# A decoder layer with expert-choice routing: x1 of the last batch ahead of x2 in the draining turns, constant matmuls between the steps of the search, casts moved to ScalarE

**Profile.** One profiled execution on the slowest core, in us unless ns is written; L12 is line 12 of the kernel. 1 busy time (PEld: TensorE's weight loads), 2 busy tenths in 40 slices (PEclk: granted clock), 3 DMA queues, 4 the chain that ended last, 5 costly groups with the idle time before them and its releaser, 6 DMA issues.

```text
span 347.3 us, 7282 instructions
## 1 busy us (share of the span) xinstructions
PE 281.4 (81%) x2319; PEld 218.8 (63%) x2319; DVE 261.5 (75%) x735; ACT 198.8 (57%) x525; POOL 169.9 (49%) x245
## 2 busy tenths in 40 slices
PE   2667999999999999999987521137999999999992
PEld 2333667666667666676765311113599999999992
DVE  1855889999999999999976338776367887788761
ACT  2232456666666756667544226560297779777960
POOL 4234466766666676666554300001427545745243
PEclk9967999999999999999999655555899999999998
DMA  7999100121111011122010010000146869777422
GB/s 219 277 281 367 41 15 21 36 56 53 54 53 33 21 54 54 54 56 55 18 38 16 14 40 1 1 0 4 52 148 159 271 191 261 195 244 217 94 26 28
DMA packets 23448, 33.18 MB, mean 96 GB/s; under 512 B 2440, under 2 KB 18572, under 8 KB 23308
## 3 DMA queue, kind: packets, MB, share of 16 engines
q1 hardware_dynamic: 20572, 29.08, 27.8%
q0 software_dynamic: 2848, 3.75, 6.3%
HBM read 27.26 MB, written 5.56 MB: 95 GB/s over the span
## 4 chain that ended last, share of the span: by engine, by line
PE 72%; DVE 15%; issue 3%; ACT 3%; DMA 2%; POOL 2%; POOLq 1%; SPq 0%; ACTq 0%; DVEq 0%
PE mm L708 9%; PE mm L774 6%; PE mm L754 5%; PE tp L623 5%; PE mm L899 4%; PE sc L721 4%; PE sc L885 4%; PE sc L887 4%; PE sc L886 4%; PE mm L901 4%; PE mm L900 4%; PE sc L681 4%; PE mm L745 3%; DVE hits L1218 3%; PE mm L783 3%
## 5 line engine op out<-in xcount | busy, mean ns | idle before, releaser
L485 POOL DMA_INDIRECT out<-yo,idx x16 | 33.2, 2076 | 41.1 <-DVE yo L1309 38.9
L471 POOL DMA_INDIRECT xg<-rows,idx x16 | 19.9, 1243 | 47.0 <-DVE idx L1280 38.8
L423 POOL TENSOR_SCALAR spread<-mv 112x1 f32<-112x1 f32 x48 | 14.0, 292 | 50.0 <-DVE mv L993 48.5
L708 PE MATMUL mm<-wqkv,xnT 128*112 128x512 f32 x64 | 34.7, 669 | 2.7 <-ACT xnT L510 2.7
L899 PE MATMUL mm<-w_hi,h_hi 128*112 128x256 f32 x128 | 36.5, 286 | 0.0
L1092 DVE TENSOR_TENSOR sm<-sc,tab 112x448 f32<-112x448 f32 x64 | 35.5, 613 | 0.6 <-PE sc L721 0.5
L900 PE MATMUL mm<-w_lo,h_hi 128*112 128x256 f32 x128 | 35.8, 280 | 0.0
L901 PE MATMUL mm<-w_hi,h_lo 128*112 128x256 f32 x128 | 35.8, 280 | 0.0
L885 PE MATMUL sc<-x_hi,w_hi 128*128 128x224 f32 x128 | 35.1, 274 | 0.5 <-DVE x_lo L1288 0.5
L887 PE MATMUL sc<-x_hi,w_lo 128*128 128x224 f32 x128 | 35.2, 275 | 0.0
L886 PE MATMUL sc<-x_lo,w_hi 128*128 128x224 f32 x128 | 35.1, 274 | 0.0
(11 more groups left out here) (194 smaller groups left out, 801.9 us busy)
## 6 DMA issues: line engine op xcount, KB each, us to landing
w1s<-w SPq DMA_DIRECT2D x8, 1024.0 KB, 7.2
w2s<-w SPq DMA_DIRECT2D x8, 1024.0 KB, 5.4
cx<-ctx_patches SPq DMA_DIRECT2D x16, 224.0 KB, 2.9
rows<-xr SPq DMA_DIRECT2D x16, 115.5 KB, 1.9
out<-xs SPq DMA_DIRECT2D x16, 112.0 KB, 2.5
xs<-x SPq DMA_DIRECT2D x3, 448.0 KB, 8.2
b2r<-b SPq DMA_DIRECT2D x1, 896.0 KB, 12.3
wqkv<-wqkvT SPq DMA_DIRECT2D x1, 768.0 KB, 5.1
```

What stands on the lines that cost most here:

```text
L485: pool.indirect_dma_start(out_rows, bass.IndirectOffsetOnAxis(ap=idx[:, h, e:e + 1], axis=0), yo[:, e % EU, h, :], None, compute_op=ALU.ad ...
L708: last = pe.matmul(mm[0][0:T, 0:2 * D], xnT[:, j % 2, c, :], wqkv[:, c, 0:2 * D], start=(c == 0), stop=(c == KD - 1))
```

**Starting point.**

| what | value |
|---|---|
| time, median of 3 (lowest to highest) | 346.33 us (345.75 to 348.43) |
| the profiled execution's own time, its span | 349.08 us, 347.3 us |
| mean granted TensorE clock over the span | 0.907 |
| PE busy | 281.4 us, 81% |
| VectorE, ScalarE, GpSimd busy | 261.5, 198.8, 169.9 us |
| share of PE in the chain that ended last | 72% |

**Computes.**

```
x = x + linear_attention(layernorm(x))      # 16 heads of 16, causal, rotary, elu + 1
x = x + depool(rmsnorm(layernorm(x)) @ W_in.T + b_in, rmsnorm(ctx))
y = layernorm(x)
prob = softmax(y @ Ws + bs).T               # 8 x 1792
vals, routes = top_k(prob, 224)             # each expert takes its 224 best tokens
h = gelu(y[routes] @ W1 + b1)               # 256 -> 1024
x = x + scatter_add((h @ W2 + b2) * vals)   # 1024 -> 256
```

**Modification.** In slots 16 and 17 TensorE, ScalarE and VectorE take x1 of batch 15 (its turn, its projection, the context sum) before x2 and the router of batch 14; GpSimd's queue is as it was. Constant matmuls, now from a table of 128 partitions filled by GpSimd at the start, stand in slots 16 and 17, after the probabilities' transpose, after every round of the search and between the steps of the positions. Four tables are cast by ScalarE (three in slot 16, `digits_b` in quarters between rounds of the first pass). The first expert's `w1_lo` on VectorE moves from ahead of the lists to behind the issue of the first gather. `keep_clock(24)` behind the index matmul becomes `keep_clock(20)`.

```diff
 gpsimd
             pool.memset(vp[:], 0.0).then_inc(vzero_ready, 1)
+            pool.memset(wide_b[:], 1.0).then_inc(wide_ready, 1)
...
             for e in range(EU):
                 gather(e)
+                if e == 0:
+                    pool.sem_inc(issued_0, 1)
 scalar, slot
+                if isinstance(k, int) and k == B:
+                    act.wait_ge(ld_tab2, 16)
+                    act.activation(before_b[:], const("before_e"), ACT.Copy)
+                    act.activation(own_h[:], ...)
+                    act.activation(pick_h[:], const("pick_e"), ACT.Copy)
+                    act.wait_ge(t2_full, k)
+                    act.activation(x1nT[:, (j + 1) % 2]..., tp[0][:, 0:KD * T], ACT.Copy).then_inc(x1nT_ready, 1)
                 if has(k - 2) and not (isinstance(k, int) and k == B + 1):
                     ...
                     normalise(2, b, r, xr[:, r, 0:D])
...
-                if has(k - 1) and isinstance(k, int) and k >= B - 2:
+                if has(k - 1) and isinstance(k, int) and B - 2 <= k < B:
                     act.wait_ge(t2_full, k)
 scalar, search
                     last.then_inc(count_a_ready, 1)
+                    if n == 0 and r < ROUNDS - 1:
+                        own = slice(r * RD // 4, (r + 1) * RD // 4)
+                        act.activation(digits_b[:, own], ..., ACT.Copy).then_inc(digits_b_ready, 1)
 tensor
             def keep_clock(n):
                 for _ in range(n):
-                    pe.matmul(sc[3][:, 0:512], ones_b[0:T, :], digits_b[:, 0:4, :]..., start=True, stop=True)
+                    pe.matmul(sc[3][:, 0:512], wide_b[:, 0:128], wide_b[:], start=True, stop=True)
...
+                if draining and k >= B:
+                    if k == B:
+                        pe.wait_ge(wide_ready, 1)
+                        keep_clock(7)
+                        turn_x1(k, j)
+                        context_in(k, j)
+                        context_rows(k, j)
+                    else:
+                        keep_clock(6)
+                    turn_x2(k, j)
+                    router(k, j)
+                    keep_clock(1)
+                    return
...
             pe.transpose(tp[0][:, 0:T], prob[:]..., ident[0:T, 0:T]).then_inc(prT_full, 1)
+            keep_clock(5)
...
                     pe.matmul(got[:, DV:CAND], minus_half_b[:], count_a[:], ...).then_inc(count_full, 1)
+                    keep_clock(4)
             pe.wait_ge(total_ready, 2)
+            pe.wait_ge(digits_b_ready, 4)
             pe.matmul(sc[0][:, 0:2], before_b[:], total[:], start=True, stop=True)
             pe.matmul(sc[0][:, 2:4], same_b[:], total[:], ...).then_inc(total_full, 1)
+            keep_clock(6)
...
-            keep_clock(8)
+            keep_clock(10)
             pe.wait_ge(tok_ready, 1)
...
             last.then_inc(list_full, 1)
+            keep_clock(2)
...
             last.then_inc(idx_full, 1)
-            keep_clock(24)
+            keep_clock(20)
 vector, tables_to_bf16
-                dve.tensor_copy(before_b[:], const("before_e"))
-                dve.tensor_copy(own_h[:], ...)
-                dve.tensor_copy(pick_h[:], const("pick_e"))
-                dve.tensor_copy(digits_b[:], ...).then_inc(tables_ready, 1)
 vector, slot
                 if draining and k == B:
                     add_x2(k, j)
                     aggr_x2(k, j)
+                    norm_x1(k, j)
+                    tables_to_bf16()
+                    add_x2(k + 1, j + 1)
+                    aggr_x2(k + 1, j + 1)
+                    logits(k, j)
+                    softmax_scale(k, j)
+                    return
...
+            dve.wait_ge(digits_b_ready, 4)
             link(dve.tensor_tensor(is_q[:], ...))
...
-            weights1(0, 0)
             dve.wait_ge(list_full, 1)
...
             dve.wait_ge(ld_b2, 32)
+            dve.wait_ge(issued_0, 1)
+            weights1(0, 0)
```

More of the change, by code:

```diff
@@ L159, in decoder_layer @@
         half_t = sb("half_t", [BE, AC], BF16)
+        wide_b = sb("wide_b", [128, 512], BF16)
         ident_b = sb("ident_b", [128, 128], BF16)
@@ L318, in decoder_layer @@
         dve_chain, dve_passed, pool_passed, act_passed = sem("dve_chain"), sem("dve_passed"), sem("pool_passed"), sem("act_passed")
-        len_ready, len_summed, place_ready, consts_ready, vzero_ready, win_ready, ident_ready, tables_ready = (
-            sem(n) for n in ("len_ready", "len_summed", "place_ready", "consts_ready", "vzero_ready", "win_ready", "ident_ready", "tables_ready"))
+        len_ready, len_summed, place_ready, consts_ready, vzero_ready, win_ready, ident_ready, tables_ready, digits_b_ready, issued_0, wide_ready = (
+            sem(n) for n in ("len_ready", "len_summed", "place_ready", "consts_ready", "vzero_ready", "win_ready", "ident_ready", "tables_ready", "digits_b_ready", "issued_0", "wide_ready"))
         prT_full = sem("prT_full")
@@ L516, in slot @@
                     act.activation(is_end[:], tp[0][0:T, 0:T], ACT.Sign).then_inc(ends_read, 1)
+                if isinstance(k, int) and k == B:
+                    act.wait_ge(ld_tab2, 16)
+                    act.activation(before_b[:], const("before_e"), ACT.Copy)
+                    act.activation(own_h[:], const("own_r").rearrange("p (h r q) -> p h r q", h=2, r=RD), ACT.Copy)
+                    act.activation(pick_h[:], const("pick_e"), ACT.Copy)
+                    act.wait_ge(t2_full, k)
+                    act.activation(x1nT[:, (j + 1) % 2].rearrange("p k t -> p (k t)"), tp[0][:, 0:KD * T], ACT.Copy).then_inc(x1nT_ready, 1)
                 if has(k - 2) and not (isinstance(k, int) and k == B + 1):
@@ L573, in _ @@
                     last.then_inc(count_a_ready, 1)
+                    if n == 0 and r < ROUNDS - 1:
+                        own = slice(r * RD // 4, (r + 1) * RD // 4)
+                        act.activation(digits_b[:, own], const("iota_r")[:, own].rearrange("t (r a) -> t r a", a=1).to_broadcast([T, RD // 4, BE]),
+                                       ACT.Copy).then_inc(digits_b_ready, 1)
             act.wait_ge(ld_b2, 32)
@@ L628, in keep_clock @@
                 for _ in range(n):
-                    pe.matmul(sc[3][:, 0:512], ones_b[0:T, :], digits_b[:, 0:4, :].rearrange("t r n -> t (r n)"), start=True, stop=True)
+                    pe.matmul(sc[3][:, 0:512], wide_b[:, 0:128], wide_b[:], start=True, stop=True)
             def keep_array(n):
@@ L979, in tables_to_bf16 @@
                 dve.memset(half_t[:], T / 2)
-                dve.tensor_copy(before_b[:], const("before_e"))
-                dve.tensor_scalar(token_h[:], const("batch"), float(T), const("t"), ALU.mult, ALU.add)
-                dve.tensor_copy(own_h[:], const("own_r").rearrange("p (h r q) -> p h r q", h=2, r=RD))
-                dve.tensor_copy(pick_h[:], const("pick_e"))
-                dve.tensor_copy(digits_b[:], const("iota_r").rearrange("t (r a) -> t r a", a=1).to_broadcast([T, RD, BE])).then_inc(tables_ready, 1)
+                dve.tensor_scalar(token_h[:], const("batch"), float(T), const("t"), ALU.mult, ALU.add).then_inc(tables_ready, 1)
             def bn_stats(n, b, j):
@@ L1154, in slot @@
                 draining = isinstance(k, int) and k >= B - 2
-                if not (draining and k == B):
+                if not (draining and k >= B):
                     add_x2(k, j)
                 key_product(k, j)
-                if not (draining and k == B):
+                if not (draining and k >= B):
                     aggr_x2(k, j)
@@ L1179, in slot @@
                     normalise(2, B - 1, (B - 1) % STEP, xr[:, (B - 1) % STEP, 0:D])
-                if isinstance(k, int) and k == B:
-                    tables_to_bf16()
                 if has(k + 1):
```

**Predicted.** From 190 to 250 us a serial chain over VectorE, ScalarE, GpSimd and TensorE, mostly at half clock, was taken as the bound. Savings 5.3 + 1.3 + 0.3 + 1.3 + 2.7 = 10.9 us, less 0.3, gave 335.7 us, range 332.5 to 340.

**After the run.** Faster: a run takes 2.8% less time than it did.

| | before | after |
|---|---|---|
| time, median of 4 | 346.17 us (345.75 to 348.43) | 337.75 us (337.24 to 338.02) |
| ratio to before, 95% interval | | 0.9721 (0.9689 to 0.9753) |
| span of the profiled execution | 347.3 us | 336.1 us |
| mean granted TensorE clock | 0.907 | 0.966 |
| PE busy | 281.4 us, 81% | 291.4 us, 87% |

A forecast was written before the change was run, and what follows sets the result against it.

The forecast's parts named there:

- The 24 constant matmuls behind the index hold TensorE behind the landed rows of the first gather; 2.7 us.: Gather: rows land at 245.3, 24 matmuls hold TensorE to 247.91; twenty at full clock end before the landing, saving 2.7 us.
- x1 turned at once, so that its sum starts near 194.8 us.: Drain, batch 15: turned at once, with copy, projection and context rows at full clock, the sum starts near 194.8, not 200.01.
- VectorE then holds the last normalisation behind the softmax of batch 14, to about 198: Drain, after the sum: VectorE's last normalisation waits for batch 14's softmax until about 198, where it was at 202.51.
- drain 5.3 us: Drain of the last batches: whole saving expected, with router and transposes at full clock, 5.3 us.
- At full clock ten rounds save about 1.3 us.: Search: a round takes 0.48 us, about 0.34 in matmuls at half clock; full clock saves about 1.3 us over ten.
- If the clock stays at half in the search, the gather's 2.7 us mostly go too; about 340 us.: Search and gather: if the search stays at half clock, its saving and the gather's mostly go, giving about 340 us.
- w_lo off the lists' path and the list matmuls at full clock 1.3 us, totals and digits 0.3.: Search end to index: without w_lo and with list matmuls at full clock, index 1.3 us earlier; totals and digits save 0.3.
- The memset at the start costs 0.3 us.: Kernel start: the added memset takes some 0.3 us off the summed saving.
- The way to slower, less clock for the experts.: Experts: added dense matmuls cut their clock to 0.85 over 98 us, costing 17 us, about 353; slower by over 1% 0.03.

**Why the prediction was right, and where it was not.**

The main cause of the shorter time is the drain of the last two batches, and in it the order of the work: from the normalised x1 of batch 15 to the search it took 15.56 us before and 9.31 after, 6.25 of the 10.0 us won between there and the experts. With the old order of x2 and x1 put back alone, all constant matmuls kept, 4.25 us of them were lost again, and the kernel's ratio to the one before rose from 0.972 to 0.980. The prediction, 335.7 us (332.5 to 340), had the measured 337.75 us in its range, and of a sum of 10.6 us the ratio gives 9.7; its terms were not all right.

- **The 24 constant matmuls behind the index hold TensorE behind the landed rows of the first gather; 2.7 us.** Right in the mechanism, a little too large. It was 2.34 us (8.94 us from the index to x_lo, then 6.60), and 12 for 24 of them in the kernel before gave 2.32 us by that one number, 1.9 us of it in the timed ratio (0.9944). What was not foreseen is how near the edge 20 are: with the subtraction of the first expert's weights (w_lo) ahead of the lists again the clock fell to 0.50, the 20 took 6.97 us instead of 4.26 and held TensorE anew, 1.6 us.
- **x1 turned at once, so that its sum starts near 194.8 us.** Right. The sum came 5.54 us earlier against the normalised x1 (8.44 us, then 2.90), predicted 5.2.
- **"VectorE then holds the last normalisation behind the softmax of batch 14, to about 198"; drain 5.3 us.** Wrong; 6.25 us were won. The softmax of batch 14 was done in time, and the normalisation began 2.50 us behind the sum, not 3.2. GpSimd's power for x2 of batch 14 took 1.61 us in the kernel before, beside VectorE's 1.22 us cast of the table digits_b; with the cast on ScalarE it took 0.56 us. With all tables put back on VectorE the power took 1.61 us, the normalisation stood behind that softmax and began 3.14 us behind the sum, and the drain was 0.73 us longer. The prediction left the third part of the change, the tables, out of its sum. By the GPSIMD Engine Reference of the Trainium skill, section Specifications, GpSimd shares its SBUF interfaces with VectorE, with contention while VectorE runs in a 2-port perf mode or reads two SBUF inputs; the trace agrees in that 0.56 became 1.61 us, though that it is this interface is argued and not shown.
- **"At full clock ten rounds save about 1.3 us."** Wrong; the search saved 0.08 us. The 0.34 us of matmuls in a round are not work at half clock but the fixed delay of tiny matmuls: 0.18 us for three or four columns at full clock, 0.19 at half. Without the forty constant matmuls between the rounds the granted clock was 0.50, the search 0.15 us longer and the whole stretch 0.35, of which 0.12 lay ahead of the search. Of these forty matmuls the kernel has next to nothing. The page TensorE: Matmul & The Clock Gate of the Trainium skill, section Single matmul latency, says that the drain of a matmul takes about the same wall-clock time at either clock and only its columns scale; the trace agrees, and by that rule, as an estimate, the term would have been near zero.
- **If the clock stays at half in the search, the gather's 2.7 us mostly go too; about 340 us.** Wrong. In the kernel without the forty matmuls it did stay at half, and yet from the index to x_lo it took 6.54 us (6.60 with them), as the constant matmuls behind the search brought the clock back in time.
- **w_lo off the lists' path and the list matmuls at full clock 1.3 us, totals and digits 0.3.** Right: from the end of the search to the index 1.36 us were won (11.16, then 9.80), predicted 1.6. With w_lo ahead of the lists again, at full clock, 1.22 us of them were lost.
- **The memset at the start costs 0.3 us.** Nothing shows it: GpSimd's next step waited for VectorE until 5.52 us, and the memset of 0.54 us began at 3.81.
- **The way to slower, less clock for the experts.** It did not happen: the granted clock was 1.00 from 240 to 290 us, and from x_lo to the end it was 98.3 us before and 98.2 after.

Two misses, 1.2 us too much for the search and about 1.0 too little for the drain, nearly cancelled. That the sum came so near is in part luck.

The drain's 6.25 us divide further. Its length was 15.56 us in the kernel before, 13.56 with the constant matmuls and the tables moved but the old order, 10.89 with the new order and the tables moved but without the 20 constant matmuls, and 9.31 with all. The constant matmuls are thus worth 1.58 us in the new order, and order and tables together 4.67 us without them; with them the order alone is worth 4.25. With the old order and the tables moved x2 of batch 14 was begun 1.96 us behind the normalised x1, where it was 3.02 before. So about 1.1 of the 4.67 us may be the tables' and 3.6 the order's, an estimate from these lines. What stays open is the exact share: the kernel before with the new order alone was not run. The parts, 4.25, 1.58 and 0.73 us, add up to 6.6 and not 6.25, as each was taken away from the whole.

**What to carry to other kernels.**

In a serial stretch, turn first what the longest chain waits for; this brought most of the time here even where the clock fell to half. Constant matmuls in TensorE's waits added the rest, 1.58 us, by keeping the clock. Such matmuls stand in TensorE's queue like any others: size them by their time at half clock, so that they end before what follows is ready, and put none where the matmuls that they would speed up have few columns. An instruction moved off one engine can also shorten its neighbour on another: read what ran beside an unusually long one.

**What the runs showed of the hardware that was not expected.**

- A matmul of 128 rows and three or four columns took 0.18 us at full and 0.19 us at half clock, while 20 matmuls of 512 columns took 4.26 us at full and 6.97 us mostly at half.
- GpSimd's power on 112x1 took 0.56 us without and 1.61 us beside VectorE's 112x2048 cast of 1.22 us, in three traces that had both; in each it ended 0.02 to 0.03 us behind the cast.
- The granted clock fell behind a short wait: with w_lo ahead of the lists TensorE had work until 231.14 us and again from 232.92, and the clock was 1.00 from 230 to 232, 0.54 from 232 to 234 and 0.50 from 234 to 236. In the kernel after it stayed at 1.00 through a wait of 1.08 us for the gather. In the search of the kernel after it moved between 0.72 and 0.94 over stretches of 5 us.
